# Cross attention with its keys divided as 122 and 32, the last 32 of four heads turned into quadrants; third weight group of the prologue turned behind the quantised rows

**Profile.** One profiled execution on the slowest core, in us unless ns is written; L12 is line 12 of the kernel. 1 busy time (PEld: TensorE's weight loads), 2 busy tenths in 40 slices (PEclk: granted clock), 3 DMA queues, 4 the chain that ended last, 5 costly groups with the idle time before them and its releaser, 6 DMA issues.

```text
span 820.2 us, 19349 instructions; the slowest of 8 cores (812.1 to 820.2 us)
## 1 busy us (share of the span) xinstructions
PE 662.1 (81%) x7634; PEld 381.6 (47%) x7634; DVE 602.2 (73%) x1511; ACT 503.9 (61%) x824; POOL 316.8 (39%) x361
## 2 busy tenths in 40 slices
PE   0187889999899898898787776977878888888887
PEld 0153444444444364565543354542445554555654
DVE  7867969899999387788768898787795625735462
ACT  4766768788788754588842476454666263536353
POOL 4848451003900454569517653526912332000000
PEclk9999999999999998999999878697989999588989
DMA  9315865200000161000200203436302401210000
GB/s 227 86 40 158 151 158 112 52 3 2 3 2 3 26 160 39 1 2 2 66 1 2 43 1 80 95 107 154 74 2 65 111 2 52 62 50 1 1 1 15
DMA packets 23450, 45.38 MB, mean 55 GB/s; under 512 B 4140, under 2 KB 15356, under 8 KB 22420
## 3 DMA queue, kind: packets, MB, share of 16 engines
q1 hardware_dynamic: 23360, 44.15, 22.1%
HBM read 37.97 MB, written 6.17 MB: 54 GB/s over the span
## 4 chain that ended last, share of the span: by engine, by line
PE 36%; DVE 24%; ACT 9%; issue 7%; POOL 6%; DVEq 6%; POOLq 5%; DMA 3%; SPq 2%; ACTq 0%
PE ps L1740 10%; PE ps L1814 5%; DVE mx L2495 5%; PE ps L1902 2%; SPq L807 2%; DVE q L2349 2%; DVE arena L2599 2%; POOL arena L1131 2%; PE ps L1771 2%; PE ps L1524 2%; PE ps L2146 2%; PE ps L1558 2%; DVEq L2508 1%; PE ps L1823 1%; DMA arena<-self_stacks_dram 1%
## 5 line engine op out<-in xcount | busy, mean ns | idle before, releaser
L2495 DVE TENSOR_REDUCE mx<-ps 128x1 f32<-128x1024 f32 x160 | 191.7, 1216 | 28.1 <-PE ps L1740 27.0
L1346 ACT ACTIVATE work<-ps 128x512 f32<-128x512 f32 x320 | 182.6, 593 | 37.2 <-PE ps L1740 28.2
L1740 PE MATMUL ps<-arena 112*32 112x512 bf16 (+1 forms) x2816 | 183.2, 370 | 14.3 <-DVE mx L2495 6.5
L1814 PE MATMUL ps<-work,values 128*32 128x256 f32 (+2 forms) x1344 | 112.4, 390 | 7.6 <-issue 5.9
L1740 PEld LDWEIGHTS ps<-arena 112*32 112x32 bf16 x2816 | 74.0, 97 | 93.0 <-issue 16.2
L1524 PE MATMUL ps<-ident 128*128 128x512 bf16 x365 | 98.4, 401 | 9.0 <-ACT arena L1447 3.6
L1814 PEld LDWEIGHTS ps<-work,values 128*32 128x32 f32 (+2 forms) x1344 | 44.3, 112 | 37.6 <-issue 8.0
L1150 POOL TENSOR_TENSOR arena<-arena,mx 128x1232 f32<-128x1232 f32 x20 | 44.8, 2242 | 41.4 <-DVEq L2602 40.5
L1524 PEld LDWEIGHTS ps<-ident 128*128 128x128 bf16 x365 | 35.0, 103 | 48.1 <-issue 12.6
L1442 ACT ACTIVATE work<-ps 77x512 f32<-77x512 f32 x80 | 43.5, 589 | 20.5 <-PE ps L1902 20.5
L1364 ACT ACTIVATE arena<-ps 2x512 bf16<-2x512 bf16 (+2 forms) x44 | 30.6, 696 | 39.6 <-PE ps L1771 39.6
(11 more groups left out here) (258 smaller groups left out, 1310.4 us busy)
## 6 DMA issues: line engine op xcount, KB each, us to landing
arena<-in_wrows_dram SPq DMA_DIRECT2D x5, 648.0 KB, 7.4
stk<-in_wrows_dram SPq DMA_DIRECT2D x5, 648.0 KB, 10.5
bias_row<-in_bias_dram SPq DMA_DIRECT2D x2, 1584.0 KB, 12.5
self_stacks_dram<-int_mem SPq DMA_DIRECT2D x14, 216.0 KB
arena<-self_stacks_dram SPq DMA_DIRECT2D x6, 432.0 KB
arena<-in_wctxT_dram SPq DMA_DIRECT2D x2, 1296.0 KB, 8.0
arena<-self_stacks_dram SPq DMA_DIRECT2D x14, 144.0 KB
arena<-self_stacks_dram SPq DMA_DIRECT2D x9, 216.0 KB
```

Source lines behind the costliest of these rows:

```text
L1346: act.activation(probs[0:kn, slot, half * 512:(half + 1) * 512], ps[0:kn, half + 2 * (last and kt % 2), :], ACT.Exp).then_inc(at.exp_done, 1)
L1740: ins = pe.matmul(dst[c:c + 32], weights[:, c:c + 32], moving, start=True, stop=True, skip_group_check=True)
L1814: ins = pe.matmul(ps[32 * q:32 * q + VW, 6, o0:o0 + SQ], value_columns(vals, kn, kt, units[i].block(q)[0]), probs[0:kn, slot, q * SQ:(q + ...
L2495: dve.tensor_reduce(mx[:, j, i, 0:1], src, AX.X, ALU.max).then_inc(at.pass1_free, 1)
```

**Timings so far.**

| what | before |
|---|---|
| three executions | 816.1, 819.16, 831.81 us |
| the profiled execution | 822.16 us, span 820.2 us on core 1 (cores 812.1 to 820.2) |
| busy share of the span | TensorE 81%, VectorE 73%, ScalarE 61%, GpSimd 39% |
| granted TensorE clock, mean of core 1 | 0.928 of full speed |
| turns of the exponentials (L1902) | 320 x 281 ns, 44.8 us busy |
| their copies (L1442) | 80 x 589 ns, 43.5 us busy |
| exponentials of cross attention (L1447) | 20 x 1223 ns, 24.5 us busy |
| mask and maximum (L2599) | 160 x 313 ns, 39.6 us busy |
| window 340 to 430 us (block 0's cross attention and what follows) | TensorE busy 76.4 of 90, VectorE 68.6, ScalarE 67.8, GpSimd 50.9 |

**Task.**

```python
B, N, C, H, FF = 2, 1024, 288, 16, 1152           # heads of 18 columns, 154 context rows
def quant_linear(q, s, qsum, w, b):
    sw = (max(w, 1) - min(w, 1)) / 255.0 + 1e-08
    zw = round(-min(w, 1) / sw) - 128.0
    qw = clip(round(w / sw[:, None]) + zw[:, None], -128.0, 127.0)
    return (q @ qw.T - qsum * zw) * (s * sw) + b
# block 0 and block 1
q8, s, sm = quant_act(layer_norm(x, ln1_g, ln1_b, 1e-06))
q, k, v = (quant_linear(q8, s, sm, w, b) for w, b in ((wq1, bq1), (wk1, bk1), (wv1, bv1)))
x = x + quant_linear(*quant_act(attn(q, k, v)), wo1, bo1)
q8, s, sm = quant_act(layer_norm(x, ln2_g, ln2_b, 1e-05))
q = quant_linear(q8, s, sm, wq2, bq2)
k = cond @ wk2.T + bk2                             # 154 keys
v = cond @ wv2.T + bv2
x = x + quant_linear(*quant_act(attn(q, k, v, mask)), wo2, bo2)
...
```

**Patch.** In cross attention the 154 keys were two tiles of 77; they are now 122 and 32. A unit is turned in three turns instead of four: two of four 128x122 pieces, and one of eight 128x32 pieces in which the head q of four is written to the partitions 32q to 32q+31, by a plain matmul with the identity. ScalarE copies 122x512 twice and 128x256 once, where it copied 77x512 four times. The values of the last 32 keys are made four times, once for each quadrant, and the second pass of the products uses 32 rows of the array for each head.

In the prologue ScalarE copies the second weight group's turns between the fourth tile of rows and the fifth. The third group is turned after the quantised rows: one turn before the self projection, one after the first group of heads, one after the second, through bank 6, and the copies are spread over ScalarE's splitting of the first heads. VectorE clips its last three rows after the quantised rows, and the loads of the first stacks wait for two groups.

```diff
@@ -516,7 +516,7 @@
         kstk2 = dims(kreg[:, 0:H * S2 // 2].bitcast(BF16), "p (h s) -> p h s", h=H)
         kT = dims(kreg[:, 0:NB * S2], "p (g s) -> p g s", g=NB)
         o = H * S2 // 2
-        MK = S2 // 2
+        MAIN, REST = S2 - 32, 32
         masked = dims(kreg[:, o:o + 4 * NT * S2], "p (j t s) -> p j t s", j=4, t=NT)
         o += 3 * NT * S2
         token_scale = kreg[:, o:o + S]
@@ -649,7 +649,7 @@
         sp_self = SelfProjection(sem)
         st_q3, st_out = Stage("q3", sem), Stage("out", sem, stacked=False)
         at_self = TwoPassAttention("self", sem, [(t * P, P) for t in range(NT)], S, 1)
-        at_cross = MaskedAttention("cross", sem, [(0, MK), (MK, MK)], S2, 1)
+        at_cross = MaskedAttention("cross", sem, [(0, MAIN), (MAIN, REST)], S2, 1)
         at_vip = TwoPassAttention("vip", sem, [(0, S2 - NVIP), (S2 - NVIP, NVIP)], S2, 2)
         self_units = [[Unit(u, l == 0) for u in range(UNITS[l])] for l in range(2)]
@@ -717,14 +717,16 @@
             return wt_act, l * WP + i + 1
-        def turn_banks(i):
-
+        def turn_banks(l, i):
+
+            if l == 0 and 3 * (NA - 1) <= i < 3 * NA:
+                return 6
             return 2 * (i % 3) if i < 3 * NA else 3 + 2 * ((i - 3 * NA) % 2)
         def copy_weights(act, l, i):
             act.wait_ge(wt_ready, l * WP + i + 1)
-            first = turn_banks(i)
+            first = turn_banks(l, i)
             if i < R1 // 2:
                 dst = dims(w1T[0:KZ, :, 2 * i * KC:2 * (i + 1) * KC], "p c (a n) -> p c a n", a=2)
                 src = dims(ps[0:KZ, first:first + 2, 0:CT * KC], "p a (c n) -> p c a n", c=CT)
@@ -1199,6 +1202,9 @@
                 for t in range(q_tiles[n]):
+                    if n == 0 and t == 4:
+                        for i in range(3, 3 * (NA - 1)):
+                            copy_weights(act, 0, i).then_inc(wt_act, 1)
                     if t % 4 == 0:
                         act.wait_ge(scale_ready, q_group_base[n] + t // 4 + 1)
                     act.activation(hbuf[:, t], src[:, t], ACT.Identity, bias=magic[:, 0:1],
@@ -1208,10 +1214,6 @@
                 if keys:
                     for kt in range(0 if q_tiles[n] < NB else 1, 2):
                         keys_hi(*keys, kt)
-                if n == 0:
-
-                    for i in range(3 * (NA - 1), 3 * NA):
-                        copy_weights(act, 0, i).then_inc(wt_act, 1)
                 if q_groups[n] == 2:
                     act.wait_ge(q8t_psum, q8t_count(n, 2))
                     act.activation(q8T[0:KC, 0:CT - 1, 4:8, :], dims(bank_bf(1, KC), "p (t c n) -> p c t n", t=4, c=2),
@@ -1233,13 +1235,15 @@
                 act.activation(self_part(l, g, which, 1)[:, cols], self_x(l, g, which)[:, cols], ACT.Copy)\
                     .then_inc(sp_self.mid.of_group(l, g), 1)
-            def split_first_group(l, bs):
+            def split_first_group(l, bs, weights_between=()):
                 act.wait_ge(bias_scaled, l + 1)
                 for b in bs:
                     act.wait_ge(sp_self.x_ready, x_base[l] + b.index + 1)
                     hi_of(l, 0, b.which, b.cols, bias=b.bias)
+                for i in weights_between:
+                    copy_weights(act, l, i).then_inc(wt_act, 1)
                 for b in bs:
                     act.wait_ge(*sp_self.left.after(l, 0, b.index + 1))
                     mid_of(l, 0, b.which, b.cols)
@@ -1271,9 +1275,11 @@
             def split_first_layer():
                 second, third = blocks[0][4:8], blocks[0][8:12]
+                copy_weights(act, 0, 3 * (NA - 1)).then_inc(wt_act, 1)
                 split_first_group(0, blocks[0][0:3])
+                copy_weights(act, 0, 3 * (NA - 1) + 1).then_inc(wt_act, 1)
                 scale_columns(second[0:3])
-                split_first_group(0, blocks[0][3:4])
+                split_first_group(0, blocks[0][3:4], (3 * NA - 1,))
                 scale_columns(second[3:4])
                 for which in (KEYS, QUERIES):
                     hi_of_second_group(which)
@@ -1402,7 +1408,7 @@
                             ins = act.activation(w[:, r - r0], w[:, r - r0], ACT.Identity,
                                                  bias=wstat[0:KC, 8, r:r + 1], scale=1.0)
                         ins.then_inc(wy_ready, 1)
-                for i in range(3 * NA if l else 3 * (NA - 1)):
+                for i in range(3 * NA if l else 3):
                     copy_weights(act, l, i).then_inc(wt_act, 1)
                 nt, g0 = LAYER_TILES[l], l * NT
                 scale_rows(l * 5, hbuf)
@@ -1437,10 +1443,12 @@
                         j = (s - 2) % 2
                         act.wait_ge(at.pv_done, count(2) + 1)
-                        for b in range(4):
-                            act.wait_ge(at.et_ready, 4 * count(2) + b + 1)
-                            act.activation(probs[0:MK, 2 * j + b // 2, (b % 2) * 512:(b % 2 + 1) * 512], ps[0:MK, 4 + b % 2, :],
+                        for b in range(2):
+                            act.wait_ge(at.et_ready, 3 * count(2) + b + 1)
+                            act.activation(probs[0:MAIN, j, b * 512:(b + 1) * 512], ps[0:MAIN, 4 + (count(2) + b) % 2, :],
                                            ACT.Copy).then_inc(at.probs_ready, 1)
+                        act.wait_ge(at.et_ready, 3 * count(2) + 3)
+                        act.activation(probs[:, 2 + j, 0:SQ], ps[:, 4 + count(2) % 2, 0:SQ], ACT.Copy).then_inc(at.probs_ready, 1)
                     if on(1):
                         slot = (s - 1) % 4
                         act.wait_ge(at.less_ready, count(1) + 1)
@@ -1601,12 +1609,16 @@
                 for which in (KEYS, QUERIES):
                     group_blocks(l, 0, which)
+                if l == 0:
+                    turn_third_group(1)
                 pe.wait_ge(sp_self.scale_ready, 2 * l + 2)
                 evacuated(l, 0, KEYS)
                 group_blocks(l, 1, KEYS)
                 if l == 0:
                     pe.wait_ge(sp_self.x_ready, 3)
                     group_blocks(0, 1, QUERIES)
+                    turn_third_group(2)
+                    pe.wait_ge(*copied(0, 3 * NA - 1))
                     value_tiles(0, range(3))
                     columns_scaled(1)
                     value_tiles(0, range(3, 4))
@@ -1690,10 +1702,12 @@
                             o0 = (NB * g + r) * D
                             pe.matmul(ps[32 * r:32 * r + VW, 4 + g // 2, 256 * (g % 2):256 * (g % 2) + S2], wkv[:, c, o0:o0 + VW],
                                       ctxT_sb[:, c, :], start=(c == 0), stop=(c == CT - 1), skip_group_check=True)
-                for kt, (k0, kn) in enumerate(at_cross.key_tiles):
-                    for c in range(CT):
-                        ins = pe.matmul(ps[0:kn, 6 + kt, 0:C], ctxT_sb[:, c, k0:k0 + kn], wkv[:, c, C:2 * C],
-                                        start=(c == 0), stop=(c == CT - 1))
+                for c in range(CT):
+                    pe.matmul(ps[0:MAIN, 6, 0:C], ctxT_sb[:, c, 0:MAIN], wkv[:, c, C:2 * C], start=(c == 0), stop=(c == CT - 1))
+                for c in range(CT):
+                    for r in range(NB):
+                        ins = pe.matmul(ps[REST * r:REST * (r + 1), 7, 0:C], ctxT_sb[:, c, MAIN:S2], wkv[:, c, C:2 * C],
+                                        start=(c == 0), stop=(c == CT - 1), skip_group_check=True)
                 ins.then_inc(at_cross.keys_mm, 1)
             def spread_token_scales(l, k):
@@ -1893,13 +1907,19 @@
                 def turn_probs(slot, n, b):
-                    k0, kn = at.key_tiles[b // 2]
-                    if 2 <= 4 * (n - n0) + b < 6:
+                    if 2 <= 3 * (n - n0) + b < 5:
                         keep_clock(2, 7)
-                    if n * 4 + b >= 2:
-                        pe.wait_ge(at.probs_ready, n * 4 + b - 1)
-                    for i in range(4):
-                        ins = pe.transpose(ps[0:kn, 4 + b % 2, i * P:(i + 1) * P], masked[:, slot, 4 * (b % 2) + i, k0:k0 + kn], identf[:, :])
+                    if n * 3 + b >= 2:
+                        pe.wait_ge(at.probs_ready, n * 3 + b - 1)
+                    if b < 2:
+                        for i in range(4):
+                            ins = pe.transpose(ps[0:MAIN, 4 + (n + b) % 2, i * P:(i + 1) * P], masked[:, slot, 4 * b + i, 0:MAIN], identf[:, :])
+                    else:
+                        for a in range(QT):
+                            for q in range(NB):
+                                ins = pe.matmul(ps[REST * q:REST * (q + 1), 4 + n % 2, a * P:(a + 1) * P],
+                                                masked[:, slot, QT * q + a, MAIN:S2], identf[:, :],
+                                                start=True, stop=True, skip_group_check=True)
                     ins.then_inc(at.et_ready, 1)
                 def step(s, unit, count, on):
@@ -1913,17 +1933,18 @@
                             keep_clock((8, 6)[s], 7)
                     if on(2):
```

(54 more changed lines are left out.)

**Outcome.** The kernel now needs 0.68% less time.

| | before | after |
|---|---|---|
| median of 20 executions | 819.55 us (816.1 to 842.8) | 816.66 us (807.27 to 840.95) |
| ratio, 95% interval | | 0.9932 [0.9907, 0.9956] |
| profiled execution | 822.16 us, spans 812.1 to 820.2 | 816.83 us, spans 799.8 to 815.0 |
| mean of the eight spans | 816.1 us | 807.5 us |
| mean granted clock of the cores | 0.928 to 0.942 | 0.909 to 0.931 |

The ratio leaves disturbed executions out. It is 0.7%, some 5.6 us; 11.5 us were forecast, and the median lies above the range of 802.5 to 815. In the profiled executions the mean core won 8.6 us and the slowest 5.2. Of the mean core's 8.6, cross attention's earlier start makes 5.7 and its shorter intervals 5.5 (3.2 in block 0, 2.3 in block 1); 0.6 were lost between the two and 2.0 from block 1's last unit to the end.

The account below looks back on a forecast made before the run. The prediction took cross attention's chain through TensorE and ScalarE, with TensorE nearly full, as the bound in block 0, and the path's waits in the prologue. 819.2 - 10 (cross attention) - 1.5 (prologue) = 807.7 us, range 802.5 to 815.

Parts of the forecast that it names:

- the 10 us for twenty units of cross attention: Cross attention: 0.5 us less per unit on average, 10 us over 20 units, allowing for VectorE's weight rows and full GpSimd.
- what a unit's chain wins: Block 0's cross attention: third turn 0.4 us and last copy 0.2 us shorter, 4.74 us a unit becoming 4.1 to 4.2.
- I count 1.5 us net: Prologue: waits and third group's copies leave the path, three turns and copies return in the self projection; 1.5 us won.
- The strongest way to slower: Cross attention: quadrant passes run serially, third turn 2.1 us, unit 5.6, about 835 us; slower by over 2% given 0.04.

**Why the prediction was wrong.**

**The main cause.** The kernel became 0.7% faster (0.9932 [0.9907, 0.9956]), some 5.6 us, half of the forecast 11.5. The step that failed is the 10 us for twenty units of cross attention, 0.5 us each. A unit that nothing holds up is as fast as forecast, 4.04 us instead of 4.74. But the new cross attention runs into GpSimd's and VectorE's work for the next block's weights, TensorE then stands idle for 2.1 to 2.4 us, and its clock falls to 1.2 GHz on six of eight cores. Block 0's fifteen intervals between units took 73.3 us before; they could take 67.0 and take 71.2 to 73.6 on five cores. In all, the mean core won 5.5 us of the 10 in the intervals of both blocks, where 8.8 would have been won without the falls. With the cross part alone the kernel was no faster (0.9993 [0.9940, 1.0047]); with 28 idle matmuls put into two waits of that kernel it was (0.9928 [0.9887, 0.9969]), with 67 us on all cores; and the whole change with them took 807.5 us, 0.985 [0.9778, 0.9922], in four executions. A second loss, whose cause is open, is a long half-clock stretch at the end of the kernel, which the slowest core has (below).

**Right: what a unit's chain wins.** The prediction took 0.6 us for the turn of the last 32 keys, like the scores, and 0.35 for its copy; they took 0.46 and 0.38, and the turns of 122 keys what those of 77 took (1.02 and 1.03 us for two). 4.1 to 4.2 us a unit were forecast at best and 4.04 measured. Block 1, whose steps carry no weight rows, won 2.5 us in three intervals (14.8 to 12.3) on seven of eight cores; the eighth had a fall of the clock there and took 13.9.

**Wrong: "I count 0.5 on average: 20 units, 10 us".** The prediction saw that GpSimd is full for some units and took a tenth of a microsecond off for it. Where GpSimd also scales and clips weight rows (2.24 us for the subtraction, 0.99 and 2.40 for the rows), its subtractions begin 5.86, 5.85 and 7.65 us apart. Before, three units in a row found their subtraction done 4.9, 3.7 and 2.6 us ahead of their exponentials, and this queue carried TensorE over the load: the longest interval there was 5.1 us. At 4.05 us a unit the same three find it done 3.5, 1.7 and 0.03 us ahead (core 0); the queue has run out, and two intervals take 6.05 and 5.83. With an earlier pair (4.86 and 4.56) that leaves 6.3 us of fifteen times 0.7. With VectorE's steps for the scales of the weights left out the idle time moved to the next interval, 4.25 and 7.65, the same sum; with the clips moved from GpSimd to VectorE the fifteen intervals took 74.5 us and more. Neither took the idle time away.

**Missing: the clock.** No term stood for it, since the granted clock was 1.00 over this stage before. On five of eight cores of the profiled execution the falls took 4.2 to 6.5 us. After the first fall TensorE is slow, the order of the three engines shifts, and a second stall comes with it; with the waits filled, no core has either between 360 and 400 us. The idle time is needed for the fall here but does not always bring it: two cores stood idle for 2.4 us and kept the full clock. The Trainium skill (TensorE: Matmul & The Clock Gate, "What's actually happening") has the clock at 1.2 or 2.4 GHz by how busy the array has been. This case's traces agree on the two levels, and the filled waits show that idle time and not thin matmuls was the cause in this stage.

**VectorE beside GpSimd.** An operation of 96x6 values took 2.10 us where it takes 0.16 to 0.22 elsewhere in the same trace, and a clip 2.55 instead of 0.46, each begun within 0.2 us of the start of GpSimd's 2.24 us subtraction and ended just behind its end (0.02 and 0.32 us). By the Trainium skill (SBUF — State Buffer, "Who interferes with whom") a VectorE instruction with two inputs in SBUF, or a `tensor_scalar` in a two-port mode, and a GpSimd instruction that reads SBUF exclude each other on a shared pair of ports, whichever starts first. Both rows agree: the subtraction kept its 2.24 us, and VectorE waited.

**Wrong in size: "I count 1.5 us net" for the prologue.** The prediction had the third group's copies leave the path and come back in part in the self projection. The mechanism was there: the rows are scaled earlier (first projection 5.4 us earlier on the mean of the cores), and the third group's copies come back as a wait of 2.31 us ahead of the value tiles, with a half-clock stretch behind it. The prediction stopped at the start of self attention, which moved by 1.1 us, and left out that the second and third group of heads are also ready earlier: cross attention starts 5.7 us earlier. The prologue alone gave 0.9958 [0.9914, 1.0002], some 3.4 us. The term was too small by some 2 us, and this hid part of the other's miss; that the time came no further from the forecast is luck.

**The strongest way to slower**, quadrant passes one behind another with 2.1 us a turn, did not come: sixteen take 0.46 us.

**Left open: the slowest core.** It wins less than the mean one. In the executions of the changed kernel that the ratio uses, the mean of the eight spans is 805.6 us at the median and the longest 812.9; for the kernel before, in another series, 813.2 and 818.1. The falls in block 0's cross attention don't explain this spread: with the cross part alone and its waits filled, without any fall there, the two are 805.7 and 813.5. What the slowest cores share is the end of the kernel. Some 70 us behind block 1's last unit a core can run at half clock for 30.7 us on end, and then takes 154.7 to 156.3 us from that unit to the end, where others take 144.4 to 148.3. Over the profiled executions of the six kernels with the new cross attention this stands on 12 of 48 cores (on a thirteenth for 20.5 us, with 152.9), and in each of the six the slowest core is one of these 13; over the two kernels with the old cross attention, with either prologue, it stands on none of 16. No run was aimed at it, so why it comes with the new cross attention is open.

**Left open: the whole time.** The sums of the intervals show what the falls cost in their stage. What they cost of the whole time is less sure: with VectorE's steps for the scales left out the sums were 3.1 us longer than in the changed kernel and the clock fell on all cores, and yet that kernel took 0.9885 [0.9835, 0.9935] of the time before.

**What to carry to other kernels.**

When a step of a pipeline gets shorter, read the other engines' longest run of full steps and the queue ahead of it, not their average load: a queue that just lasted will run out. And where TensorE gets a new wait, look at the granted clock core by core; if it falls there, a few matmuls into unused PSUM inside the wait can keep it up. Here the work behind the wait began no later for them (2.6 us behind the start of the matmuls ahead of it, and 2.7 without them). A start that moves little may still bring later inputs forward; read the whole stage.

**What the hardware showed unexpectedly.**

- TensorE's clock fell after an idle time of 2.1 to 2.4 us in a stage in which it was otherwise busy (25.77 of the 30 us from 332 us on, on core 1, which fell at 366.3). It did so on six of eight cores running the same program, on core 2 for 3.4 us only, and on core 7 after a second idle time of 1.88 us; two cores with 2.4 us of idle time had no fall. With that time filled no core had half clock between 360 and 400 us.
- Eight float32 turns of 32 columns by plain matmul, spread over four quadrants, let the next matmuls start 0.46 us behind their own start, less than half of the 1.02 us of eight turns one behind another.
- A tiny operation of VectorE with two inputs waited out a long one of GpSimd: 2.10 us for 96x6 values, which take 0.16 to 0.22 in four other places.
- Cores that run the same program can keep different clocks for long: 30.7 us of half clock on end on some, 6.8 to 10.2 us in the same place on the others, and 154.7 to 156.3 us for work that takes those 144.4 to 148.3.
